# Four residual layers on 8-sample groups: layer 1 of each half beside layers 2 and 3 of the half before it

## The chip, the core and the metric

The kernel runs on one core of one Trainium2 chip. The metric is device time in microseconds. Before the change three runs took 21915.61, 21920.51 and 21940.25 us (median 21920.51).

## What is computed

The input `x` is (512, 16, 64, 64) in float32. Four residual layers follow one another, each on a group normalisation of `x` (two channels to a group):

```python
x = x + _L0(_gn(x))   # attend-infer: correlate each 64x64 frame with a 28x28 digit (VALID), softmax, two small
                      # dense layers -> where; cut a 28x28 digit by cubic interpolation at where; dense layers ->
                      # what; decode a digit; place it back into the frame at where
x = x + _L1(_gn(x))   # rfft2, complex 3x3 convolution over the frequencies, irfft2
x = x + _L2(_gn(x))   # real 3x3 convolution, last row and column zeroed
x = x + _L3(_gn(x))   # two gates: relu(sign(<u, sum v>)) * u and the same for v
```

`_gn` takes mean and variance of each sample and pair of channels over 2 x 64 x 64 values. A sample is independent of all others.

## The kernel before

The batch is cut into 64 groups of 8 samples. Layer 0 works on a whole group, layers 1 to 3 on its two halves of 4 samples. Every engine has an order of its own, written out by hand: `turn(g, a)` in each engine's block runs layers 1 to 3 of both halves of group `g`, and sets the pieces of layer 0 of the next group `a = g + 1` between them (`first`: in the even half, `second`: in the odd half). 63 such turns form the loop; layer 0 of group 0 stands alone ahead of them, the last group's turn has no layer 0.

One half's work, in order: `normalise(t, i, 1)` and the fold (lines 918 to 963), the DFT `half_freq` (L1255), a store to `zs` and a load back in another layout (L389, L395), the mixing matmuls `half_mix` (L1274), a store to `ys` and a load back (L402, L407), `half_inverse` (L1284 to L1291, DVE adds at L978), `normalise(t, i, 2)`, the round trip over `xs` (L416, L419), `half_conv2` (L1303 to L1305), the round trip over `y2s` (L425, L429), `half_layer3` (L991, `normalise(t, i, 3)`), `half_gate` (L1313, L1008, L1011), `half_turn` (L1321) and the output store (L438). Each step needs the one before it. One buffer `work`, one `bsmall`, and PSUM banks 4 to 7 serve all of these steps; layer 0 has banks 0 to 3, `cut`, `frm`, `small` and `big`.

Layer 0 of a group: load (L320), `layer0_norm` (L804 to L818), 12 copies into `cut` and a shifted copy by DMA (L826, L326, L327), the correlation in four chunks of 15 matmuls (L1076), softmax (L834 to L845, L521), `where` (L1093 to L1107), the profiles (L860 to L885), the cut (L1139), the digits (L1158), `what` (L1167 to L1198), the decoded digit's trip over `ds` (L379, L383), the placing (L1209, L914) and the sum into `x1` (L1224, L1238). SP issues every DMA of the kernel, in one order; POOL has one multiplication per group (L496).

Of the kernel before, what the change touches and what calls it, by code (L numbers as in the profile page):

```python
# [15 lines left out]
F32 = mybir.dt.float32  # L16
# [26 lines left out]
B_LINKS = 19  # L43
# [8 lines left out]
    "vector_link": LINKS, "xd_loaded": 32, "xd_copied": 1, "conv": 4, "conv_copied": 4, "conv_max": 1, "max_turned": 1,  # L52
# [8 lines left out]
    "dec_sig": 1, "dec_stored": 16, "digit_loaded": 64, "aa": 4, "aa_copied": 4, "x1": 8, "x1_copied": 8,  # L61
}

HALF_SIGNALS = {
    "b_squares": 3, "b_sums": 3, "b_variance": 3, "b_deviation": 3, "b_stats": 3, "b_scales": 3, "b_xn_ready": 3, "b_xn_rest": 3,
    "b_link": B_LINKS, "moments": 1, "dft": 5, "dft_copied": 5, "z_stored": 64, "v_loaded": 32,
    "mixed": 5, "mixed_copied": 5, "y_stored": 32, "y_loaded": 64, "corr": 1, "corr_copied": 1, "idft": 4,
    "x2_ready": 4, "xn2_stored": 32, "edge_cleared": 1, "v2_loaded": 16, "conv2": 6, "conv2_copied": 6,
# [5 lines left out]
def constants():  # L74
# [32 lines left out]
    sel = np.zeros((2, 8, 2, SH, 8, 2, SH, 32))  # L107
    for a in range(8):
        for t in range(SH):
            for par in range(2):  # L110
                rows = 2 * np.arange(32) + par
                sel[0, a, 0, t, a, par, t] = 1
                sel[0, a, 1, t, a, par, t] = np.cos(th)[rows]
                sel[1, a, 0, t, a, par, t] = np.sin(th)[rows]
    k["sel"] = sel.reshape(128, 2048)
# [12 lines left out]
def layouts(a):  # L128
# [19 lines left out]
    w["where_w1"] = t.reshape(CM, XS, 2 * HID + 1)  # L148
# [21 lines left out]
    t = np.zeros((HID + 1, 4, D * D), np.float32)  # L170
# [22 lines left out]
    for ky in range(3):  # L193
        for kx in range(3):
# [7 lines left out]
PERSIST = ["toep", "where_w1", "where_w2", "where_wloc", "where_bloc", "what_w1", "what_b1",  # L202
           "what_w2", "what_b2", "what_wloc", "what_bloc", "dec_w1", "dec_b1", "dec_w2", "dec_b2", "dec_w3",
# [3 lines left out]
def program(nc, x, out, src, groups=GROUPS):  # L207
    ctx = ExitStack()
    with ctx:
# [84 lines left out]
        def _(sp):  # L294
# [1130 lines left out]
```

## Time and profile before

| | |
|---|---|
| median of 3 runs | 21920.51 us |
| the profiled execution: its time, its span | 21914.35 us, 21912.6 us |
| busy: PE, DVE, ACT, POOL | 12807.0, 9587.5, 6091.1, 358.0 us |
| mean granted TensorE clock | 0.755 of full speed |
| share of DMA in the 16 engines' span | 46.8% |
| one even half (10106 to 10272): PE, DVE, ACT busy, clock | 100.44, 81.32, 38.55 of 166 us, 0.77 |
| one odd half (10272 to 10444): PE, DVE, ACT busy, clock | 99.36, 68.14, 56.95 of 172 us, 0.73 |
| chain that ended last, by engine | DMA 32%, PE 32%, DVE 18%, issue 6%, ACT 6%, SP's queue 5% |
| first group's layer 0 ends; last group's turn begins | 323.2 us, 21589.0 us |

How to read it: the span is the time from the first to the last instruction of one profiled execution. Busy times of engines overlap, so their sum says nothing of the span. The chain that ended last is followed back from the last instruction, at each step to what released it. A line such as L501 is that of a helper (`copy`); the names beside it tell which copy it is.

### The profile page before, as it was taken

Reading aid. Unit: us, or ns where it says so; the run is one execution under the profiler, and the core shown is the slowest. Engines: PE = TensorE matmul, PEld = TensorE weight load, DVE = VectorE, ACT = ScalarE, POOL = GpSimd, SP = SyncE. Lnnn points to the kernel's source line nnn. Section 1 sums busy time; section 2 is a strip of 40 time slices with the busy share of each in tenths; the row PEclk is TensorE's granted clock in tenths of the full one; section 3 lists DMA queues with packets and bytes.
Section 4 is the critical chain, followed back from the end, with each engine's and each line's share of the span. In section 5 each row is a group of like instructions: output and inputs, shape, how many; then the busy total and the mean of one; then the engine's idle time right before and its main releaser. Section 6 shows DMA issues by size and latency. Waiting matters only on the chain.

```text
span 21912.6 us, 261312 instructions
## 1 busy us (share of the span) xinstructions
PE 12807.0 (58%) x105344; PEld 8069.7 (37%) x105344; DVE 9587.5 (44%) x11034; ACT 6091.1 (28%) x12350; POOL 358.0 (2%) x73
## 2 busy tenths in 40 slices
PE   4565566555655665556656655566556555665564
PEld 2333333333333333333333333333333333333332
DVE  3444444444344444444444444444444444444443
ACT  1222222322222223222222222222322222223222
POOL 0000000000000000000000000000000000000000
PEclk8777777777777777777777777777777777777776
DMA  3444545444445454454454444544544445444443
GB/s 75 105 103 95 109 95 108 100 102 105 101 97 107 97 108 99 101 106 99 99 108 97 104 101 97 111 97 100 106 100 104 101 97 111 97 100 105 101 104 82
DMA packets 2526010, 2208.87 MB, mean 101 GB/s; under 512 B 1262273, under 2 KB 2409040, under 8 KB 2426296
## 3 DMA queue, kind: packets, MB, share of 16 engines
q1 hardware_dynamic: 2525070, 2193.59, 46.8%
q8 instruction: 927, 15.19, 0.3%
q14 instruction: 13, 0.10, 0.0%
HBM read 1335.69 MB, written 719.30 MB: 94 GB/s over the span
## 4 chain that ended last, share of the span: by engine, by line
DMA 32%; PE 32%; DVE 18%; issue 6%; ACT 6%; SPq 5%; ACTq 0%; DVEq 0%
DMA work<-zs 9%; DMA ys<-fcb 6%; DMA work<-y2s 4%; DVE work L944 4%; DMA work<-ys 4%; PE PS L1274 4%; DMA y2s<-work 3%; PE PS L1255 3%; ACT cut L501 3%; DVE work L943 3%; PE PS L1303 3%; PE PS L1305 3%; PE PS L1304 3%; PE PS L1313 3%; PE PS L1289 3%
## 5 line engine op out<-in xcount | busy, mean ns | idle before, releaser
L1076 PE MATMUL PS<-cut,t_toep 128*111 128x416 f32 x7680 | 3002.7, 549 | 705.8 <-DMA cut<-cut 705.8
L1076 PEld LDWEIGHTS PS<-cut,t_toep 128*111 128x111 f32 x7680 | 1374.0, 181 | 2221.8 <-issue 1501.5
L978 DVE TENSOR_TENSOR x<-x,PS 128x256 f32<-128x256 f32 x1024 | 385.8, 419 | 3324.6 <-PE PS L1291 3324.6
L501 ACT ACTIVATE work<-PS 96x504 f32<-96x504 f32 (+4 forms) x1920 | 1009.7, 555 | 2798.3 <-PE PS L1305 1894.1
L1274 PE MATMUL PS<-work,mix_w 128*64 128x68 f32 x16384 | 783.2, 271 | 1402.2 <-DMA work<-zs 1402.2
L1255 PE MATMUL PS<-work,t_dft 128*128 128x469 f32 (+1 forms) x1280 | 759.0, 759 | 1237.5 <-DVE work L963 1237.5
L991 DVE SCALAR_TENSOR_TENSOR x<-work,t_live,x 128x2048 f32<-128x2048 f32 x128 | 301.0, 2351 | 2529.4 <-DMA work<-y2s 2529.4
L501 ACT ACTIVATE cut<-PS 32x112 f32<-32x112 f32 (+1 forms) x2560 | 986.8, 385 | 1048.0 <-PE PS L1139 980.2
L1274 PEld LDWEIGHTS PS<-work,mix_w 128*64 128x64 f32 x16384 | 740.2, 182 | 1438.9 <-issue 1356.5
L501 ACT ACTIVATE fcb<-PS 128x476 f32<-128x476 f32 (+2 forms) x896 | 604.9, 675 | 2366.4 <-PE PS L1274 1795.8
L615 ACT ACTIVATE work<-x,bsmall 128x64 f32<-128x64 f32 x3072 | 1066.7, 446 | 248.8 <-DVE bsmall L936 248.8
L944 DVE TENSOR_TENSOR work<-work,bsmall 128x1536 f32<-128x1536 f32 x384 | 1083.0, 2820 | 13.3
L602 ACT ACTIVATE work<-x 128x2048 f32<-128x2048 f32 x256 | 489.2, 1911 | 1651.1 <-DVE x L991 1349.5
L1139 PE MATMUL PS<-cut,frm 64*64 64x28 f32 x16384 | 610.7, 237 | 570.8 <-DMA cut<-pt 559.7
L1255 PEld LDWEIGHTS PS<-work,t_dft 128*128 128x128 f32 x1280 | 342.4, 280 | 1617.6 <-DVE work L963 1255.0
L1167 PE MATMUL PS<-cut,t_what_w 128*100 128x128 f32 x3584 | 566.3, 336 | 609.8 <-DVE cut L896 609.8
L891 DVE TENSOR_TENSOR cut<-cut,small 128x896 f32<-128x896 f32 x64 | 69.9, 1093 | 1841.5 <-DMA small<-rnt 1841.5
L923 DVE TENSOR_REDUCE bsmall<-work 128x32 f32<-128x2048 f32 x384 | 875.2, 2279 | 0.0
L943 DVE TENSOR_TENSOR work<-x,bsmall 128x1536 f32<-128x1536 f32 x384 | 817.4, 2129 | 10.9
L1139 PEld LDWEIGHTS PS<-cut,frm 64*64 64x64 f32 x16384 | 596.6, 158 | 591.1 <-issue 586.6
L1303 PE MATMUL PS<-work,t_l_taps 128*96 128x512 f32 (+1 forms) x1536 | 737.6, 562 | 124.2 <-DMA work<-xs 124.2
L1313 PE MATMUL PS<-work,t_halves 128*128 128x512 f32 x1024 | 610.5, 751 | 302.7 <-DVE work L1001 301.1
(165 smaller groups left out, 20018.8 us busy)
## 6 DMA issues: line engine op xcount, KB each, us to landing
work<-zs SPq DMA_DIRECT2D x256, 1139.0 KB, 12.4
work<-xs SPq DMA_DIRECT2D x128, 1408.0 KB, 6.9
ys<-fcb SPq DMA_DIRECT2D x256, 578.0 KB, 7.9
cut<-cut SPq DMA_DIRECT2D x128, 1056.0 KB, 9.5
y2s<-work SPq DMA_DIRECT2D x128, 1056.0 KB, 5.6
raw<-x_dram SPq DMA_DIRECT2D x1024, 128.0 KB, 2.8
frm<-pd SPq DMA_DIRECT2D x512, 256.0 KB, 7.6
cut<-rnd SPq DMA_DIRECT2D x512, 256.0 KB, 9.9
```

What stands on the lines that cost most here:

```text
L501: return nc.scalar.activation(o, i, ACT.Copy)
L615: ins = nc.scalar.activation(view(work, XNB + frames * p + (1 if step > 1 else N) * s_, (step, 64)), half(i, 512 * p + 64 * s_, (1, 64)), ...
L923: nc.vector.tensor_reduce(view(bsmall, BST + pairs, (1, pairs)), view(work, SQ, (64, pairs), (1, 64)), AX, ALU.add).then_inc(on["b_sums"], 1)
L943: blink(nc.vector.tensor_tensor(dst, source, wide(BRS), ALU.mult), t)
L944: nc.vector.tensor_tensor(dst, dst, wide(BNM), ALU.add).then_inc(on["b_xn_ready"], 1)
L1076: ins = mm(bank(j, 0, CM, 0, (XS, 32), (1, XS)), view(tab["toep"], CM * e, (1, CM)), view(cut, 1 + FS * 32 * j + XP * (PAIRED[e] % 3) + PA ...
L1139: ins = mm(bank(2 * (t4 % 2) + u, 64 * u, 64 * u + 64, 28 * j, (1, D)), rows(frm, 64 * u, 64 * u + 64, 64 * (8 * s_ + 4 * q2 + r), (1, 64) ...
L1255: mm(bank(4 + k % 4, 0, 128, 0, (1, w)), tab["dft"][:, :], view(work, XNB + 7 * NA * k, (1, w)), start=True, stop=True).then_inc(on["dft"], 1)
L1274: ins = mm(o, l, row(r_), start=j == 0 and m == 0, stop=m == len(terms) - 1 and n1 > 0, skip_group_check=True)
L1289: mm(bank(4 + k, 0, 128, 256 * j, (1, 256)), tab["idft"][:, :], view(work, YK + 2 * SH * NH * (2 * k + j), (NH, 2 * SH), (1, 32)), start=j ...
L1303: mm(bank(b, 0, 96, 0, (1, N * m)), tap(1), view(work, v, (1, N * m)), start=True, stop=False, skip_group_check=True)
L1313: mm(bank(4 + k, 0, 128, 0, (1, 512)), tab["halves"][:, :], view(work, PRODS + 512 * k, (1, 512)), start=True, stop=True).then_inc(on["gat ...
```

## The change

It sets layer 1 of half `u` beside layers 2 and 3 of half `u - 1`. A turn is now one half (`turn(g, a, i, ahead, behind)`); there are 129 of them, the first with layer 1 alone (`behind=False`), the last with layers 2 and 3 alone. Layer 1 gets its own buffers (`wa`, `asmall`, `msmall`), semaphores and PSUM banks 4 and 5; layers 2 and 3 keep `work`, `bsmall` and banks 6 and 7. So each has two banks where there were four, and waits for the reader of a bank from the third piece on. `x1` has three slots of 256 columns instead of two: layer 1 reads slot `i` and writes slot `2 * i`.

Of layer 0, the load, the normalisation and chunks 0 to 2 of the correlation stand in the even turn; chunk 3 and all the rest, from the softmax to `x1`, in the odd turn. `cut` is smaller: two chunks' worth of frames at a time, so that the copies for chunks 2 and 3 wait for the matmuls of chunks 0 and 1, and every chunk has its own shifted copy by DMA. The correlation's result stands in `cut` instead of `fcb`. The tables `where_w1` and `dec_w3` share one buffer `wbig`, into which each is loaded anew in every group (1.1 and 1.4 MB).

All DMAs of layer 0 move from SP's queue to POOL's; SP keeps those of layers 1 to 3. The selector matmul of `half_inverse` runs on 32 rows instead of 128, after a copy of two columns by ACT (`columns`). One product of 2048 columns in the fold becomes two of 1024.

```diff
-    half = lambda i, off, *d: view(x1, 256 * i + off, *d)      # x1: 4096 columns, now 8 * 768
 @block.sync
+            def turn(g, i, ahead, behind):
...
+                if behind:
+                    half_columns(t)
+                if ahead:
+                    half_windows(u)
+                    half_windows_back(u)
+                if behind:
+                    half_back(t)
+                if ahead:
+                    half_mixed(u)
+                if behind:
+                    half_out(t)
 @block.gpsimd
+            def turn_even(a):
+                layer0_load(a, False)
+                layer0_where_w(a)
+                layer0_copies(a, 0)
+                layer0_copies(a, 1)
+                layer0_copies(a, 2)
+            def turn_odd(a):
+                layer0_copies(a, 3)
+                layer0_profiles(a)
+                layer0_profiles_back(a, 0)
+                layer0_norms(a)
+                layer0_profiles_back(a, 1)
+                layer0_dec_w(a)
+                layer0_norms_back(a)
+                layer0_rec(a)
+                layer0_rec_norms(a)
+                layer0_wrx(a)
+                layer0_digit(a)
 @block.vector
+            def turn(g, a, i, ahead, behind):
...
+                if behind:
+                    second_norm(t, slot, 2)
+                if ahead:
+                    first_norm(u, i)
+                if first:
+                    layer0_norm(a)
+                    layer0_copies(a, 0)
+                    layer0_copies(a, 1)
+                if second:
+                    layer0_max(a)
+                    layer0_diag(a)
+                    layer0_shift(a)
+                if behind:
+                    second_edge(t)
+                if second:
+                    layer0_where(a)
+                if behind:
+                    second_layer3(t, slot)
+                if second:
+                    layer0_profiles(a)
+                if ahead:
+                    first_inverse(u, i)
+                if first:
+                    layer0_copies(a, 2)
+                if second:
+                    layer0_cut_norms(a)
+                if behind:
+                    second_gate(t, slot)
+                if first:
+                    layer0_copies(a, 3)
+                if second:
+                    layer0_digits(a)
+                    layer0_what(a)
+                    layer0_dec(a)
+                    layer0_aa(a)
 @block.tensor
-            def layer0_conv(a, first, last):
+            def layer0_conv(a, j):
+                pe.wait_ge(on[f"xd_loaded_{j}"], a * 16 + 16)
...
+            def turn(g, a, i, ahead, behind):
...
+                if first:
+                    layer0_stats(a)
...
+                if behind:
+                    second_conv2(t)
...
+                if ahead:
+                    first_mix(u)
+                if behind:
+                    second_stats(t, 3)
+                if first:
+                    layer0_conv(a, 0)
+                    layer0_conv(a, 1)
+                if second:
+                    layer0_profiles(a)
+                    layer0_norms(a)
+                if ahead:
+                    first_inverse(u)
+                if second:
+                    layer0_cut(a, 0, 4)
+                if behind:
+                    second_gate(t)
+                if first:
+                    layer0_conv(a, 2)
+                if second:
+                    layer0_digits(a, 0)
+                    layer0_digits(a, 2)
+                if behind:
+                    second_turn(t, slot)
+                if second:
+                    layer0_what(a)
...
```

On ACT the piece around the mixing's copies (`fcb<-PS`) moves. In the even half before it reads:

```order
L507 ISA
L508 ACTIVATE frm<-raw 128x4096
L509 REGISTER_ALU
L511 ACTIVATE small<-small 128x32
L501 ACTIVATE fcb<-PS 128x68x7 x4
L501 ACTIVATE fcb<-PS 128x68x6
L639 REGISTER_ALU
L501 ACTIVATE bsmall<-PS 128x128
L645 ISA
L646 ACTIVATE work<-x 128x512
```

In the changed kernel, in the even turn (L551 is the helper `copy`, L674 and L682 are the square root and the rest of layer 3's normalisation):

```order
L714 REGISTER_ALU
L551 ACTIVATE work<-PS 96x4x63
L720 ACTIVATE work<-x 128x2048
L551 ACTIVATE fcb<-PS 128x68x7 x4
L551 ACTIVATE fcb<-PS 128x68x6
L672 REGISTER_ALU
L674 ACTIVATE bsmall<-bsmall 128x32
L682 ACTIVATE work<-x,bsmall 128x64 x8
L566 ISA
```

The square of layer 3's input (L720), which waits for the load back from `y2s`, now stands ahead of the mixing's copies.

On PE the end of the odd half changes. Before, `what` (L1174 to L1198) stands behind layer 2's convolution and ahead of layer 3's statistics:

```order
L1304 MATMUL PS<-work,t_l_taps 96x4x63
L1305 MATMUL PS<-work,t_l_taps 96x4x63
L1174 MATMUL PS<-big,t_what_w 100x128 x8
L1181 MATMUL PS<-big,t_what_wloc 10x8 x2
L1185 MATMUL PS<-big,t_dec_w 100x8 x2
L1190 MATMUL PS<-big,t_dec_w 100x8 x8
L1198 MATMUL PS<-t_dec_w,d 8x392 x8
L1245 REGISTER_ALU
L1246 MATMUL PS<-bsmall,t_ones 128x64
```

In the changed kernel all of layer 0 from the digits (L1265) on stands behind layer 3's gate sums (L1432):

```order
L1432 MATMUL PS<-work,t_halves 128x512 x4
L1254 REGISTER_ALU
L1265 MATMUL PS<-cut 32x28 x128
L1442 MATMUL PS<-t_ident,x 128x128 x16
L1274 MATMUL PS<-cut,t_what_w 100x128 x28
L1281 MATMUL PS<-big,t_what_w 100x128 x8
L1288 MATMUL PS<-big,t_what_wloc 10x8 x2
L1292 MATMUL PS<-big,t_dec_w 100x8 x2
L1297 MATMUL PS<-big,t_dec_w 100x8 x8
L1307 MATMUL PS<-wbig,d 8x392 x8
```

Nothing of layers 1 to 3 is left beside `what` (L1274 to L1307) there but the transposes of L1442.

SP's queue in the odd half held, from the load for layer 2 on:

```order
L419 DMA work<-xs 128x11x256
L363 REGISTER_ALU
L367 DMA frm<-pd 32x32x64 x8
L422 ISA
L424 REGISTER_ALU
L425 DMA y2s<-work 96x11x256
L426 ISA
L429 DMA work<-y2s 64x2048 x2
L375 DMA cut<-rnd 32x2048 x8
L379 DMA ds<-cut 8x784
L383 DMA digit<-ds 28x8x28 x4
```

POOL's queue in the odd turn of the changed kernel ends with (L515 is its multiplication):

```order
L481 DMA cut<-rnt 32x896
L482 DMA small<-rnt 28x128
L491 DMA frm<-pd 32x32x64 x8
L499 DMA cut<-rnd 32x2048 x8
L511 ISA
L515 TENSOR_TENSOR frm<-frm,cut 128x2048
L504 DMA ds<-cut 8x784
L508 DMA digit<-ds 28x8x28 x4
```

The digit's trip (L504, L508) now stands behind the multiplication in the same queue.

## Rows read from the trace of the kernel before

**Rows 1.** Timeline of DVE: start us, us, engine line op out<-in xcount [idle before].
```profile
10106.36 2.29 DVE L921 TENSOR_REDUCE bsmall<-x 128x32 f32<-128x2048 f32 x1 [2.48 <-ACT x L501]
...
10125.87 0.18 DVE L963 SCALAR_TENSOR_TENSOR work<-bsmall 128x32 f32<-128x32 f32 x1
...
10202.25 1.76 DVE L944 TENSOR_TENSOR work<-work,bsmall 128x1536 f32<-128x1536 f32 x1
...
10444.07 2.29 DVE L921 TENSOR_REDUCE bsmall<-x 128x32 f32<-128x2048 f32 x1 [1.74 <-ACT x L501]
```

**Rows 2.** Timeline of PE in the same group.
```profile
10154.17 0.48 PE L1274 MATMUL PS<-work,mix_w 128*64 128x68 f32 x2 [12.47 <-DMA work<-zs]
...
10184.65 0.52 PE L1284 MATMUL PS<-t_idft,work 128*64 128x128 f32 x4 [1.27 <-DMA work<-ys]
...
10198.22 0.43 PE L1246 MATMUL PS<-bsmall,t_ones 128*128 128x64 f32 x2 [0.87 <-DVE bsmall L923]
...
10217.29 1.10 PE L1303 MATMUL PS<-work,t_l_taps 128*96 128x512 f32 x2 [1.57 <-DMA work<-xs]
...
10332.11 5.79 PE L1139 MATMUL PS<-cut,frm 64*64 64x28 f32 x192
...
10348.86 0.71 PE L1284 MATMUL PS<-t_idft,work 128*64 128x128 f32 x4 [10.97 <-DMA work<-ys]
```

**Rows 3.** Timeline of ACT in the same group.
```profile
10132.15 0.85 ACT L501 ACTIVATE work<-PS 128x469 f32<-128x469 f32 x2 [0.39 <-PE PS L1255]
...
10156.88 0.61 ACT L501 ACTIVATE fcb<-PS 128x476 f32<-128x476 f32 x1 [14.03 <-PE PS L1274]
```

**Rows 4.** Timeline of DVE, layer 0's normalisation and copies, layer 3's start.
```profile
10136.53 4.42 DVE L806 TENSOR_REDUCE small<-frm 128x32 f32<-128x4096 f32 x1 [1.94 <-ACT frm L508]
...
10152.42 6.72 DVE L826 COPY cut<-frm 64x704 f32<-64x704 f32 x12
...
10245.75 2.35 DVE L991 SCALAR_TENSOR_TENSOR x<-work,t_live,x 128x2048 f32<-128x2048 f32 x1 [28.32 <-DMA work<-y2s]
```

**Rows 5.** Timeline of SP's queue in the same group.
```profile
10161.58 6.27 SPq L402 DMA_DIRECT2D ys<-fcb  x2
...
10332.79 1.38 SPq L402 DMA_DIRECT2D ys<-fcb  x2
...
10379.26 15.53 SPq L367 DMA_DIRECT2D frm<-pd  x8
```

**Rows 6.** DMA issues: out<-in queue op xcount, KB each, median us to landing.
```profile
cut<-cut SPq DMA_DIRECT2D x128, 1056.0 KB, 9.5
...
cut<-rnd SPq DMA_DIRECT2D x512, 256.0 KB, 9.9
```

**Rows 7.** Timeline of the first group's layer 0, which runs alone.
```profile
164.18 46.38 PE L1076 MATMUL PS<-cut,t_toep 128*111 128x416 f32 x120 [29.65 <-DMA cut<-cut]
...
215.87 0.77 PE L1087 MATMUL PS<-small,t_ones 128*111 128x128 f32 x2 [0.69 <-DVE small L840]
...
233.31 0.36 DVE L860 TENSOR_SCALAR fcb<-small 128x384 f32<-128x384 f32 x1 [1.24 <-ACT small L535]
...
244.87 0.27 ACT L501 ACTIVATE big<-PS 56x128 f32<-56x128 f32 x1 [5.80 <-PE PS L1123]
...
263.31 3.83 PE L1158 MATMUL PS<-cut 64*32 64x28 f32 x128 [1.40 <-ACT cut L501]
...
278.17 9.14 PE L1167 MATMUL PS<-cut,t_what_w 128*100 128x128 f32 x56 [4.87 <-DVE cut L896]
...
304.99 0.56 DVE L908 TENSOR_SCALAR cut<-cut 8x784 f32<-8x784 f32 x1 [13.27 <-ACT cut L592]
...
320.67 0.37 PE L1238 MATMUL PS<-cut,frm 32*64 32x64 f32 x15 [1.17 <-issue]
```

**Rows 8.** Timeline of POOL and DVE where POOL multiplies.
```profile
10425.16 5.60 POOL L496 TENSOR_TENSOR frm<-frm,cut 128x2048 f32<-128x2048 f32 x1 [332.85 <-DMA cut<-rnd]
...
10426.43 5.94 DVE L944 TENSOR_TENSOR work<-work,bsmall 128x1536 f32<-128x1536 f32 x1
```

More of the change, by code:

```diff
@@ L310, in _ @@
             sp.wait_ge(mixing, SETUP)
-            def layer0_load(a, first):
-                b0 = a * S if first else sp.snap(a * S)
-                for s in range(S):
-                    if not first and s % 4 == 0:
-                        sp.wait_ge(on["x1"], a * per["x1"] - 4 + s)
-                        passed(sp)
-                    for u in range(2):
-                        d = x[bass.ds(b0 + s, 1), 8 * u:8 * u + 8].rearrange("s c n m -> n (s c) m")
-                        sp.dma_start(rows(raw, 64 * u, 64 * u + 64, 512 * s, (64, 8), (1, 64)), d).then_inc(on["raw_loaded"], 16)
@@ L488, in _, with layer0_load @@
             nc.gpsimd.memset(view(small, NX, (1, FR)), 0.0).then_inc(cleared, 1)
-            nc.gpsimd.memset(view(cut, FR * FS, (1, 8)), 0.0).then_inc(cleared, 1)
+            nc.gpsimd.memset(cut[:, 904:5896], 0.0).then_inc(cleared, 1)
             nc.gpsimd.memset(view(frm, 4096, (1, 2)), 0.0).then_inc(cleared, 1)
             nc.gpsimd.sem_inc(on["out_stored"], 16)
-            with pool.Fori(0, groups) as a:
+            def layer0_load(a, first):
+                b0 = a * S if first else pool.snap(a * S)
+                for s in range(S):
+                    if not first and s % 4 == 0:
+                        pool.wait_ge(on["x1"], a * per["x1"] - 4 + s)
+                        passed(pool)
+                    for u in range(2):
+                        d = x[bass.ds(b0 + s, 1), 8 * u:8 * u + 8].rearrange("s c n m -> n (s c) m")
+                        pool.dma_start(rows(raw, 64 * u, 64 * u + 64, 512 * s, (64, 8), (1, 64)), d).then_inc(on["raw_loaded"], 16)
@@ L1038, in _ @@
             layer0_norm(0)
-            layer0_copies(0)
+            for q in range(4):
+                layer0_copies(0, q)
             layer0_max(0)
@@ L1062, in _ @@
             pe.wait_ge(cleared, 5)
-            fc = lambda X: rows(fcb, 0, CM, FR * X, (1, FR))
+            fc = lambda X: rows(cut, 0, CM, FC + FR * X, (1, FR))
             def layer0_stats(a):
@@ L1385, in _ @@
             layer0_stats(0)
-            layer0_conv(0, 0, 4 * TAPS)
+            for j in range(4):
+                layer0_conv(0, j)
             layer0_max(0)
```

854 lines of the change are left out of this document (438 added, 416 removed).

## Prediction

> **What bounds the kernel now.** I read the busy shares and the chain that ended last, then the timelines of one group in the middle of the loop. No engine is full: in a half of 166 or 172 us PE is busy 100 us at most. The chain is one third DMA, one third PE, one fifth DVE: it is the latency of one dependent sequence, layers 1, 2 and 3 of a half, that sets the time. A group takes 10444.07 - 10106.36 = 337.7 us [rows 1], and 63 of those make 21275 of the 21913 us. So the question is how long a group is when two such sequences run side by side and layer 0 is laid anew between them.
>
> **Working.** I lay out each new turn. Zero is PE's statistics matmul for layer 2 of the half behind; only what ends last is carried on. First the pieces both turns share. Layer 2's normalisation ends 5.8 us after that matmul (10198.22 to 10204.01) [rows 1, 2]. Layer 1's, with the fold, takes 19.7 us (10106.36 to 10126.05) [rows 1]: 25.5. The DFT and its copies end at 10133.00, 6.9 later [rows 3]: 32.4. From layer 2's first matmul over its copies and the `y2s` round trip to layer 3's first add it is 28.5 us (10217.29 to 10245.75) [rows 2, 4]. The mixing's copies take 4.7 (10156.88 to 10161.58), the `ys` round trip 16.1 where nothing else is on the queues (10332.79 to 10348.86) [rows 2, 3, 5], the inverse 11.3 (10184.65 to 10198.22 less one 2.3 us sum) [rows 2].
>
> *Even turn.* Layer 0's second sum ends 8.0 after the DFT's copies (10133.00 to 10140.95): 40.4; conv2 waits for its statistics on PE and starts at 41. Layer 3's add starts at 41 + 28.5 = 69.5; I add 2 for the two shifted copies that POOL sends meanwhile: 71.5. Then 2.4 for the add [rows 4], 1.9 for the square on ACT, 4.7 for the mixing's copies, which now stand behind that square: 80.5. The mixing's input had long been there (32.4 + 21.2 = 53.6, from 10133.00 to 10154.17) [rows 2, 3]. `ys` is back at 96.6, but PE first does two chunks of correlation, each 46.38 / 4 = 11.6 [rows 7]: 103.7. Inverse, with its small copy: 115.4. Three copies by DVE, 6.72 / 12 each [rows 4]: 117.1. The shifted copy takes 9.5 us at 1056 KB [rows 6]; it is half as large now, I take 7: 124.1. Chunk 2: 135.7. Transposes and their copies: 3. **Even turn: 139 us.** The layer-0 load is hidden while POOL gives out its 16 DMAs in under 28 us, 1.75 us each.
>
> *Odd turn.* Chunk 3 hides under the normalisation. Its copy, the maximum and the spread take 6.1 (210.56 to 216.64) [rows 7]: 38.5. Then 28.5, 2.4, 1.9 and 4.7: 76.0. Layer 3's normalisation and products, 9 (5.8 as layer 2's, 3.2 for a table load and the products): 85.0. The profiles and norms, 11.8 (233.31 to 245.14) [rows 7]: 96.8; `ys` is back at 92.1 and hidden. PE's share of the inverse, 10: 106.8. The cut is 5.8 us for three quarters [rows 2], so 8: 114.8. Now layer 0's norms come by eight POOL DMAs. The trace shows no DMA issued by POOL: below stand SP's 1.38 / 2 = 0.7 us for one of few pieces and 15.53 / 8 = 1.9 for those of 1024 pieces [rows 5], above POOL's only long instruction, 5.6 us [rows 8]. I take 0.9 for small ones and SP's 1.9 for the large, nearest to SP's because the transfers set SP's pace there. So 7.2 and 2.9 to land: 124.9, and 4.8 for the product (1.1) and layer 3's four gates (3.7), which stand behind it on DVE: 129.7. From the first digit matmul, a microsecond before, to `what` it is 14.9 (263.31 to 278.17): 143.7, and from `what` to the last matmul of `x1` 42.9 (278.17 to 321.04) [rows 7]: 186.6. POOL adds 2.5 over SP's issues of the digit's trip. Its multiplication comes late: `what_h1` at 152.8, eight issues 7.2, landing 9.9 [rows 6], 5.6 for itself: 175.5, while the digit is decoded at 171.1 (27.4 from `what` to 305.55 [rows 7]) and its trip stands behind it: 4.4 more. **Odd turn: 193.5 us.**
>
> A group: 139 + 193.5 = 332.5, 5.2 less than now: 63 x 5.2 = 328 us. At the end stand two turns without layer 0 of 105 each (32.4, 28.5, 2.4, 1.9, 4.7, 16.1 and 10 as above, 9 for gates, sum and transposes) and one with layers 2 and 3 alone of 81 (10198.22 to 10217.29, 28.5, and the 33.6 us that the span has behind its last L991): 291 where 323.6 stand, -33; the first group's layer 0, with POOL's issues, +8: -25 in all. 21914 - 353 = **21560 us**, against a profiled execution of 21914.35 that lies 6 us under the median, 1.6% faster. Where did the overlap go? The tail from `what` to `x1`, 43 us, lay under layer 2 and 3 of the same half; now nothing is beside it, and every wait of PE in the even turn is filled with chunks that the inverse waits for. Two PSUM banks instead of four I cost at nothing: a bank's reader (0.6 us [rows 3]) is shorter than its writer in each piece, and if it were not, the price is a fraction of a microsecond for each of the some 20 pieces. The two table loads into `wbig` have 25 us and more before their readers.
>
> On POOL's handovers the Trainium skill, page DMA: Bandwidth & Descriptors, Latency and other measured facts, gives about 1 us to the first byte for a software-generated DMA and 0.6 for SP's. As an estimate by that page, five handovers on the odd path add 2 us a group, 126 us in all; no row here shows it.
>
> **Rivals.**
> (1) *POOL is slow at the pieces; slower than before.* A load of layer 0 has 512 pieces, a `frm<-pd` 1024. Take 2.8 and 5.6 us, the row's upper bound. Even: loading starts with `x1` at -0.5 and lands at -0.5 + 16 x 2.8 + 5 = 49.3, 17 us late, and all of layers 2 and 3 stands behind it on DVE and PE: 156. Odd: the eight large ones run from 122 to 166.8, then 7.2, 9.9 and 5.6: 189.5; from the decoded digit to `x1` it is 15.5 [rows 7] and 2.5: 207.5. A group of 363.5, **23510 us**. It decides from 1.75 us a load, or 3.9 us a large one. For it: POOL and DVE are seen to hold each other up, 5.94 us instead of 1.76 for the same DVE product while POOL multiplies [rows 1, 8]. Against it: SP's 0.7 to 1.9. Chance 0.26. The Trainium skill, page SBUF — State Buffer, SBUF: two separate sides, says that POOL cannot write descriptors while DVE runs in a mode that takes their shared port; by that rule the issues would stretch under DVE's copies, which is this rival's direction.
> (2) *Transfers collide; slower.* SP's and POOL's queues now run at once. Before, where the shifted copies met the `ys` trip, it took 23.1 instead of 16.1 (10161.58 to 10184.65), its issue 6.27 instead of 1.38 [rows 2, 5]. If the trips on the path stretch so, the even turn gains 5, the odd turn 12: 349.5, **22630 us**. Against it: most trips have slack (22 us for `zs`, 7 and 5 for `ys`). Chance 0.15. The rule that the issuing queues share the same 16 engines and interleave (the Trainium skill, page DMA: Bandwidth & Descriptors, Issuing engines are not separate DMA queues) points to it.
> (3) *POOL issues at half of what I take*, 0.4 us. The norms come 3.9 sooner, 2.5 and 4.4 fall away, 0.5 in the even turn: 321, **20840 us**. Chance 0.14.
> (4) *Nothing is won*: a few waits I missed, 5 us a group in all, eat the gain: 21914. Chance 0.07.
>
> **Numbers.** My forecast has 0.38, for a band of 21200 to 21850 of its own (issues of 0.5 to 1.2 us, the contention term 0 to 4). A measurement of this kernel tells 0.2% (44 us) from no change. Faster: 0.38 + 0.14 = 0.52; same 0.07; slower 0.26 + 0.15 = 0.41. The range runs from 20900, which leaves out the lower half of (3), to 23450, which leaves out the upper half of (1).
>
> **What would show it.** Turns of unequal length, near 139 and 193; in the odd one PE idle between `what` and `x1` with DVE and ACT idle too; in the even one PE's idle time ahead of the third chunk ended by the DMA `cut<-cut`, and none ended by `raw`; mixing copies right behind ACT's square (L720). POOL's issue rows at 0.9 and 1.9 us. It is wrong if issues of `raw` take over 1.75 us, if `ys` or `y2s` trips grow by more than 3 us, or if the even turn is over 150.

## The result and the profile after

The changed kernel takes 22376.42 us (median of 4 runs, 22352.46 to 22412.42) against 21928.31 us of the kernel before in the same session: a ratio of 1.0206, 95% interval 1.0188 to 1.0223. It is slower by 2.1%; the forecast was 1.6% faster. The time lies inside the predicted range, on the side of the rivals (1) and (2), and neither of them is what happened.

The page of the changed kernel: busy times, then the chain that ended last, by engine.

```profile
PE 14365.9 (64%) x105088; PEld 8698.1 (39%) x105088; DVE 9402.0 (42%) x11162; ACT 5982.9 (27%) x12352; POOL 2668.5 (12%) x3912
...
PE 51%; DVE 20%; DMA 11%; ACT 8%; issue 8%; POOL 1%; SPq 0%; POOLq 0%; DVEq 0%; ACTq 0%
```

DMA's share of the chain fell from 32% to 11% and PE's rose from 32% to 51%: the two sequences do run side by side, and the waits for transfers went as forecast. But PE is busy 1559 us longer than before (12807.0), with as good as the same matmuls (105088 against 105344), and the granted clock is 0.724 against 0.755.

From the first to the last of 64 digits placed (L1318, 243.39 to 22034.25) it is 21790.9 us, 345.9 a group, against 337.5 before (L1209, 310.36 to 21572.40) and 332.5 forecast. Here is PE in one group, with the same zero as in the prediction, the statistics of layer 2 (L1361 on `msmall`). The group shown, 348.2 us, is 2.3 above the mean. Even turn, 141.0 us (forecast 139):

```profile
10269.22 0.68 PE L1361 MATMUL PS<-msmall,t_ones 128*128 128x64 f32 x2 [4.34 <-issue]
...
10309.52 1.97 PE L1420 MATMUL PS<-work,t_l_taps 128*96 128x512 f32 x2
...
10347.18 4.35 PE L1389 MATMUL PS<-wa,mix_w 128*64 128x68 f32 x72 [18.23 <-ACT fcb L551]
...
10352.61 22.55 PE L1181 MATMUL PS<-cut,t_toep 128*111 128x416 f32 x60
10376.42 0.46 PE L1399 MATMUL PS<-t_idft,asmall 128*128 128x128 f32 x2 [1.26 <-ACT asmall L551]
...
10393.84 12.95 PE L1181 MATMUL PS<-cut,t_toep 128*111 128x416 f32 x30 [0.91 <-DMA cut<-cut]
...
10410.20 0.43 PE L1361 MATMUL PS<-msmall,t_ones 128*128 128x64 f32 x2 [0.77 <-ACT work L551]
```

Odd turn, 207.2 us (forecast 193.5):

```profile
10420.90 13.02 PE L1181 MATMUL PS<-cut,t_toep 128*111 128x416 f32 x30
...
10481.75 4.35 PE L1389 MATMUL PS<-wa,mix_w 128*64 128x68 f32 x72 [7.31 <-ACT fcb L551]
...
10499.57 1.09 PE L1220 MATMUL PS<-t_ident,small 128*96 128x128 f32 x4 [12.74 <-DVE small L936]
...
10507.83 0.77 PE L1399 MATMUL PS<-t_idft,asmall 128*128 128x128 f32 x2 [0.78 <-ACT asmall L551]
10508.97 2.07 PE L1405 MATMUL PS<-wa,t_idft 128*128 128x256 f32 x4 [0.37 <-ACT asmall L551]
10510.97 2.07 PE L1407 MATMUL PS<-t_sel,asmall 32*128 32x512 f32 x2
...
10524.99 13.86 PE L1246 MATMUL PS<-cut,frm 64*64 64x28 f32 x256
...
10547.33 3.70 PE L1432 MATMUL PS<-work,t_halves 128*128 128x512 f32 x4 [4.77 <-DVE work L1094]
...
10567.62 8.10 PE L1274 MATMUL PS<-cut,t_what_w 128*100 128x128 f32 x56
...
10602.91 6.65 PE L1318 MATMUL PS<-frm,digit 128*128 128x256 f32 x16 [8.83 <-DMA digit<-ds]
...
10611.43 1.59 PE L1347 MATMUL PS<-cut,frm 32*64 32x64 f32 x128
10617.40 0.68 PE L1361 MATMUL PS<-msmall,t_ones 128*128 128x64 f32 x2 [4.38 <-issue]
```

The inverse begins at 10507.83, 97.6 us into the odd turn, where the forecast has 96.8; what differs before it nearly cancels. Then the inverse takes 17.2 us instead of 10, the cut 13.86 instead of 8, and at the end PE stands 4.4 us behind the last matmul of `x1` with "issue" as the reason. A pair of the inverse's matmuls of 512 columns (L1407) takes 2.07 us in this turn and 1.12 in the even one. POOL, the part of the change I feared most, is quick (the row of DVE among its rows is read further down):

```profile
10265.74 5.43 POOL L425 DMA_DIRECT2D raw<-x_dram  x8 [12.52 <-PE PS L1347]
...
10320.45 3.34 DVE L895 COPY cut<-frm 64x704 f32<-64x704 f32 x6
...
10322.83 1.07 POOL L432 DMA_DIRECT2D cut<-cut  x1 [39.73 <-DVE cut L895]
10324.43 0.51 POOL L432 DMA_DIRECT2D cut<-cut  x1 [0.53 <-issue]
...
10543.55 6.25 POOL L491 DMA_DIRECT2D frm<-pd  x8
10576.31 3.90 POOL L499 DMA_DIRECT2D cut<-rnd  x8 [26.51 <-PE PS L1274]
10588.73 4.50 POOL L515 TENSOR_TENSOR frm<-frm,cut 128x2048 f32<-128x2048 f32 x1 [8.53 <-DMA cut<-rnd]
```

0.68 us for one DMA of a load, 0.51 for most shifted copies, 0.78 for one of `frm<-pd` and 0.49 for one of `cut<-rnd`.

The granted clock (PEclk) in three stretches of that odd turn: the wait ahead of the inverse, the inverse, the cut.

```profile
core 0: us, PE busy (x) PEld busy (x) DVE busy (x) ACT busy (x) POOL busy (x), PEclk, DMA share, GB/s
10486.80:10507.80 21.00, 3.48 (x14) 2.55 (x13) 14.88 (x31) 5.71 (x14) 3.78 (x6) 0.56 0.61 140
10507.80:10525.00 17.20, 16.80 (x27) 7.20 (x28) 4.32 (x9) 2.17 (x4) 2.19 (x5) 0.50 0.73 177
10525.00:10538.80 13.80, 13.80 (x258) 13.74 (x257) 1.44 (x3) 3.86 (x7) 0.00 (x0) 0.50 0.01 2
```

PE is busy 30.6 of 31 us in the inverse and the cut, and is granted 0.50 all the same, the 1.2 GHz level. In the kernel before, the 1.2 GHz matmuls at the start of the inverse give way to 2.4 GHz at the end of its first piece, and it is done in 9.8 us (10348.86 [rows 2] to 10358.64):

```profile
10351.82 1.72 PE L1291 MATMUL PS<-t_sel,bsmall 128*128 128x512 f32 x2
10353.38 1.03 PE L1289 MATMUL PS<-work,t_idft 128*128 128x256 f32 x4
```

### The profile page after: what moved, and what is told of

Its sections match the earlier page's. It is cut to its first block, busy times and chain, and to the rows that moved or that the text cites. A ratio compares the mean times of both kernels' runs of the same rounds, so it can differ in the third digit from the quotient of the medians.

```text
span 22370.2 us, 262898 instructions
## 1 busy us (share of the span) xinstructions
PE 14365.9 (64%) x105088; PEld 8698.1 (39%) x105088; DVE 9402.0 (42%) x11162; ACT 5982.9 (27%) x12352; POOL 2668.5 (12%) x3912
## 4 chain that ended last, share of the span: by engine, by line
PE 51%; DVE 20%; DMA 11%; ACT 8%; issue 8%; POOL 1%; SPq 0%; POOLq 0%; DVEq 0%; ACTq 0%
PE PS L1181 10%; DMA y2s<-work 4%; PE PS L1246 4%; DMA work<-y2s 4%; PE PS L1407 4%; PE PS L1405 4%; PE PS L1420 3%; PE PS L1421 3%; PE PS L1422 3%; PE PS L1370 3%; ACT cut L551 3%; PE PS L1389 3%; PE PS L1307 2%; PE PS L1274 2%; PE PS L1318 2%
## 5 line engine op out<-in xcount | busy, mean ns | idle before, releaser
L551 ACT ACTIVATE cut<-PS 32x112 f32<-32x112 f32 (+2 forms) x2816 | 1214.9, 431 | 3773.7 <-PE PS L1181 2308.6
L1389 PE MATMUL PS<-wa,mix_w 128*64 128x68 f32 x16384 | 834.8, 279 | 1697.8 <-ACT fcb L551 1670.8
L1389 PEld LDWEIGHTS PS<-wa,mix_w 128*64 128x64 f32 x16384 | 776.5, 188 | 1750.7 <-ACT fcb L551 1689.3
L1370 PE MATMUL PS<-wa,t_dft 128*128 128x469 f32 (+1 forms) x1280 | 634.8, 648 | 1054.3 <-DVE wa L1020 1054.3
L551 ACT ACTIVATE work<-PS 96x504 f32<-96x504 f32 (+2 forms) x1280 | 710.5, 570 | 1488.0 <-PE PS L1422 1370.2
L1432 PE MATMUL PS<-work,t_halves 128*128 128x512 f32 x1024 | 811.2, 939 | 394.5 <-DVE work L1094 387.3
L1405 PE MATMUL PS<-wa,t_idft 128*128 128x256 f32 x2048 | 881.0, 573 | 46.9 <-ACT asmall L551 46.9
L1407 PE MATMUL PS<-t_sel,asmall 32*128 32x512 f32 x1024 | 889.5, 962 | 0.0
L1420 PE MATMUL PS<-work,t_l_taps 128*96 128x512 f32 (+1 forms) x1536 | 857.6, 643 | 18.3 <-DMA work<-xs 18.3
L425 POOL DMA_DIRECT2D raw<-x_dram x1024 | 695.1, 687 | 1148.7 <-PE PS L1347 791.3
L1421 PE MATMUL PS<-work,t_l_taps 128*96 128x504 f32 (+1 forms) x1536 | 801.7, 606 | 0.0
L1318 PE MATMUL PS<-frm,digit 128*128 128x256 f32 x1024 | 424.3, 603 | 562.3 <-DMA digit<-ds 562.3
L551 ACT ACTIVATE wa<-PS 128x469 f32<-128x469 f32 (+1 forms) x640 | 334.3, 529 | 1641.4 <-PE PS L1370 1639.9
L1422 PE MATMUL PS<-work,t_l_taps 128*96 128x504 f32 (+1 forms) x1536 | 756.8, 576 | 0.0
```

Source lines behind the costliest of these rows:

```text
L551: return nc.scalar.activation(o, i, ACT.Copy)
L1318: ins = mm(bank(k, 0, 128, 256 * j, (1, 256)), view(digit, 128 * s_, (1, 128)), view(frm, WRY + 256 * s_, (1, 256)), start=j == 0, stop=Tr ...
L1370: mm(bank(4 + k % 2, 0, 128, 0, (1, w)), tab["dft"][:, :], view(wa, XNB + 7 * NA * k, (1, w)), start=True, stop=True).then_inc(on["dft"], 1)
L1389: ins = mm(o, l, row(r_), start=j == 0 and m == 0, stop=m == len(terms) - 1 and n1 > 0, skip_group_check=True)
L1405: mm(bank(4 + k % 2, 0, 128, 256 * j, (1, 256)), tab["idft"][:, :], view(wa, YK + 2 * SH * NH * (2 * k + j), (NH, 2 * SH), (1, 32)), start ...
L1407: mm(bank(4 + k % 2, 0, 128, 0, (1, 512)), rows(asmall, 32 * k, 32 * k + 32, ES, (1, 128)), rows(tab["sel"], 32 * k, 32 * k + 32, 0, (1, 5 ...
```

## The experiments

**One edit on the selector.** What differs in the inverse is the selector matmul: 32 rows instead of 128.

```diff
-  rows(asmall, 32 * k, 32 * k + 32, ES, (1, 128)), rows(tab["sel"], 32 * k, 32 * k + 32, 0, (1, 512)),
+  view(asmall, ES, (1, 128)), tab["sel"][:, :],
```

> The selector matmul of the inverse (L1407) runs on all 128 rows again; the output of layer 1 is changed by that, the amount of work is not. In the odd turn of the changed kernel PE is busy without a break from the inverse on (10507.8) and its granted clock stays at 0.50 for 45 us; in the kernel before, with 128 rows, it rose to 1.00 some 4 us after the inverse began. Theory A (the 32-row selector is why the clock stays low): the odd turn's inverse falls from 17.2 to 11 or 12 us and the cut from 13.9 to about 8, some 12 us a group, 62 x 12 = 740: 21640 us. Theory B (what counts is that PE had little to do in the 21 us ahead of the inverse): the selector is no part of it, inverse 17 and cut 13.9 as now: 22376 us. Theory C (the mixed-in DMAs or DVE slow the matmuls, not the clock): also 22376, with the clock unchanged.

Measured: 21374.29 us, ratio 0.9734 (0.9718 to 0.9751), that is 1035 us less than the changed kernel (by the two ratios; 4.7% of the kernel before), from four matmuls a turn that do more arithmetic in the same number of columns. Theories B and C fall. The same three stretches:

```profile
10337.40:10358.30 20.90, 3.45 (x13) 2.55 (x13) 14.86 (x31) 5.62 (x14) 3.76 (x6) 0.54 0.61 137
10358.30:10368.30 10.00, 9.59 (x26) 5.95 (x26) 4.31 (x9) 2.17 (x4) 2.21 (x5) 0.76 1.03 234
10368.30:10376.00 7.70, 7.70 (x258) 7.61 (x257) 1.44 (x3) 3.86 (x7) 0.00 (x0) 1.00 0.37 104
```

The wait ahead is as empty as before (3.45 us busy of 20.9), the inverse starts at 0.50 as before, but now the clock comes up within it, the inverse takes 10.0 us and the cut 7.7 at 1.00. I had expected 740; a group is 16 us shorter, not 12. In the turns shown 13 of them are the inverse and the cut; 2.6 fall ahead of the inverse, which begins 95.0 us into the odd turn instead of 97.6, since layer 2's convolution and the mixing's matmuls get to the high clock sooner there.

**Filling the wait.** 17 matmuls that nobody reads stand in PE's waits ahead of the inverse, the selector as in the changed kernel.

```diff
                 if second:
+                    filler(14)
                     layer0_profiles(a)
+                    filler(3)
                     layer0_norms(a)
```

> 17 matmuls of 512 columns that nobody reads (bank 0, 128 rows) in PE's waits of the odd turn ahead of the inverse: 14 ahead of the profiles' transposes (idle 12.7 us there, they take 14 x 0.94 = 13 us at the low clock, 7 at the high one), 3 ahead of the norms' transpose. Theories A and B both say that the inverse then starts at the high clock: inverse 17.2 to 9 us, cut 13.9 to 8, 13 us a group saved: 21570 us. If the clock falls back all the same once the 32-row selectors run, the inverse gains some and the cut nothing: 22000. If the filler only delays the transposes (no clock effect): 22400.

Measured: 22025.09 us, ratio 1.0030 (1.0019 to 1.0042): 386 us less than the changed kernel by the ratios, 37% of what the selector gives. The stretches again:

```profile
10290.60:10311.00 20.40, 18.32 (x48) 8.08 (x47) 14.88 (x31) 5.75 (x14) 3.85 (x6) 0.92 0.61 140
10311.00:10320.30 9.30, 8.87 (x26) 4.17 (x26) 4.32 (x9) 2.17 (x4) 2.12 (x4) 1.00 1.05 239
10320.30:10331.70 11.40, 11.40 (x258) 11.30 (x257) 1.44 (x3) 3.86 (x7) 0.00 (x0) 0.63 0.29 81
```

The inverse now runs at 1.00 throughout (9.3 us), but the clock falls in the middle of the cut (0.63, 11.4 us), although PE did not pause. With 128 rows the same cut ran at 1.00 for its whole 7.7 us, so its tiles alone don't account for the fall. So a raised clock is not held by this sequence for long, and a low one is not lifted by it: the idle time ahead and the rows both count. The middle forecast (22000) was the right one.

**The same edit in the kernel before**, to see whether the effect needs the new order at all.

```diff
-  view(bsmall, ES, (1, 128)), view(tab["sel"], 512 * k, (1, 512)), start=False
+  rows(bsmall, 32 * k, 32 * k + 32, ES, (1, 128)), rows(tab["sel"], 32 * k, 32 * k + 32, 512 * k, (1, 512)), start=False
```

> The kernel before with its selector matmul (L1291) on 32 rows instead of 128, nothing else; the output of layer 1 is changed by that, the number of matmuls and their columns are not. Theory A (matmuls on 32 rows don't lift the clock, whichever kernel they stand in): both inverses of a group fall back to or stay at 0.50 and take 16 to 17 us instead of 11.3, the cut behind the odd one 10 instead of 5.8: 15 us a group, 950 us, 22850 us, a ratio near 1.04. Rival (the clock hangs in the changed kernel on where its inverse stands, and the rows matter only there): below 1.005.

Measured: 22773.32 us, ratio 1.0377 (1.0356 to 1.0397). PE in an even half of it:

```profile
10244.33 0.52 PE L1284 MATMUL PS<-t_idft,work 128*64 128x128 f32 x4 [1.20 <-DMA work<-ys]
...
10254.94 2.07 PE L1291 MATMUL PS<-t_sel,bsmall 32*128 32x512 f32 x2
10256.94 2.08 PE L1289 MATMUL PS<-work,t_idft 128*128 128x256 f32 x4
...
10260.95 5.58 PE L1076 MATMUL PS<-cut,t_toep 128*111 128x416 f32 x8
```

From the inverse's first matmul to the correlation behind it it is 16.6 us, where it was 9.6 (10184.65 [rows 2] to 10194.23); in the odd half 17.1 against 9.8. Together 14 us a group, of which 13 show in the time. The cut's part of my expectation was wrong: 192 of its 256 matmuls stand ahead of the inverse there, and took 5.79 us as before.

**A selector of 128 rows that computes the same.** The four corrections go into four blocks of `fcb`, each in its 32 rows, the rest zero.

```diff
+                dve.wait_ge(on["y_stored"], t * per["y_stored"] + per["y_stored"])
+                nc.vector.memset(view(fcb, 0, (1, 512)), 0.0).then_inc(on["blocks_cleared"], 1)
...
-                copy(view(asmall, ES, (1, 128)), bank(4, 0, 128, 0, (1, 128))).then_inc(on["corr_copied"], 1)
+                act.wait_ge(on["blocks_cleared"], t * per["blocks_cleared"] + 1)
+                for k in range(4):
+                    ins = copy(rows(fcb, 32 * k, 32 * k + 32, 128 * k, (1, 128)), bank(4, 32 * k, 32 * k + 32, 0, (1, 128)))
+                ins.then_inc(on["corr_copied"], 1)
```

> The changed kernel with a 128-row selector matmul that computes the same as the 32-row one: ACT writes the corrections as four blocks of 32 rows into a cleared part of fcb, so that the other rows are zeros; the table stays as small as it is. Theory A: as with 128 rows and a changed output (ratio 0.973), plus three more small copies on ACT, 0.6 us a turn on the path, 63 x 1.2 = 75 us: 21450 us, ratio 0.977. Rival (zeros in the rows count as rows left out, because what matters is the arithmetic done): the clock stays low and the ratio is 1.02 or more.

Measured: 21589.39 us, ratio 0.9838 (0.9822 to 0.9854). Zeros in the added rows lift the clock too. The copies cost more than I said: 3.5 us a group instead of 1.2: the odd inverse takes 12.1 us instead of 10.0, of which 0.8 is the longer wait for the copies and the rest a clock that comes up later, and the even one 8.7 instead of 7.8.

**The loop's jump.** Two groups in one lap, in the changed kernel and in the one before.

```diff
-                with pe.Fori(1, groups - 1) as g:
-                    turn(g, pe.snap(g + 1), 0, True, True)
-                    turn(g, pe.snap(g + 1), 1, True, True)
+                with pe.Fori(0, (groups - 2) // 2) as p:
+                    for j in (1, 2):
+                        g = pe.snap(p * 2 + j)
+                        turn(g, pe.snap(g + 1), 0, True, True)
+                        turn(g, pe.snap(g + 1), 1, True, True)
```

> Two groups in one lap of the loop of SP, ACT, DVE and PE: the same instructions, 31 laps instead of 62. Theory D (the 4.4 us that PE stands still between x1's last matmul and the next statistics is the jump of the loop, on the path in the changed kernel and hidden beside other work in the one before): 31 x 4.4 = 136 us less, 22240 us. Rival (it waits there for DVE's or ACT's work, which the profile doesn't name): 22376 us, and the 4.4 us stand in every group.

> The kernel before with two groups in one lap of the loops of SP, ACT, DVE and PE: the same instructions, 31 laps fewer. Theory D (the jump is there hidden beside other work: PE's stands under DVE's sums, 2.5 us of idle time): ratio 1.000, within 30 us. Rival (the jump costs 4.4 us in either kernel): 31 x 4.4 = 136 us less, 0.994.

Measured: 22319.67 us, ratio 1.0156 (1.0139 to 1.0173) against the 1.0206 of the changed kernel, 110 us of the 136 expected; in the kernel before 21922.30 us, ratio 0.9990 (0.9980 to 1.0000). So the jump stands on the path after the change and beside other work before it. In the changed kernel 61 such waits ahead of L1361 hold 256 us, 4.2 each; with two groups in a lap 30 hold 124.

**The mixing's copies first on ACT.**

```diff
-                if behind:
-                    second_squares(t, slot)
                 if ahead:
                     first_mix(u)
                 if behind:
+                    second_squares(t, slot)
                     second_root(t, 3)
```

> ACT copies the mixing's results ahead of the square of layer 3's input, in both turns; nothing else is moved. With two banks the mixing's third piece waits for ACT's first copy, so 82 of its 138 matmuls stand behind layer 3's add: PE idle 18.2 us (even) and 7.3 us (odd) ended by fcb. Theory E (the order on ACT together with two banks costs time on the path): the statistics of layer 3 come 5 us sooner in the even turn and 2.6 to 3 in the odd turn, and all behind them: 8 us a group, 500 us: 21880 us. Rival (the chunks or the ys trip set the end anyway, or the ys trip now meets the y2s trip and both stretch): within 60 us of 22376.

> The same, and ACT copies the mixing's results ahead of the square of layer 3's input. With the 32-row selector this gave only 96 of the 500 us expected, while the even turn's inverse fell to the low clock (L1405 and L1407 at 2.07 us for a pair instead of 1.12). Theory E (the order is worth 5 us in the even turn and 3 in the odd one, and the clock took it): 500 us under the kernel with blocks alone, ratio 0.954. Rival (the order is worth nothing): 0.977.

Measured: 22320.74 us, ratio 1.0162 (1.0146 to 1.0179), and on top of the blocks 21433.67 us, 0.9767 (0.9751 to 0.9784): 96 and 155 us, not 500. Theory E is mostly wrong. With the 32-row selector the even turn lost its clock; chunks, then inverse:

```profile
10354.28 0.69 PE L1360 MATMUL PS<-bsmall,t_ones 128*128 128x64 f32 x2 [16.85 <-DVE bsmall L1052]
10354.76 24.27 PE L1180 MATMUL PS<-cut,t_toep 128*111 128x416 f32 x60
...
10385.79 2.07 PE L1406 MATMUL PS<-t_sel,asmall 32*128 32x512 f32 x2
```

The two chunks take 24.27 us instead of 22.55, since PE now stands idle for 16.9 us ahead of them, and a selector pair 2.07 instead of 1.12. With 128 rows the even turn is 141.5 us, as it was with the blocks alone (141.2):

```profile
10258.75 0.69 PE L1366 MATMUL PS<-bsmall,t_ones 128*128 128x64 f32 x2 [19.73 <-DVE bsmall L1058]
10259.23 23.73 PE L1186 MATMUL PS<-cut,t_toep 128*111 128x416 f32 x60
```

The statistics come only 2.4 us sooner: they wait for DVE's sums, which end 6.9 us after layer 3's add begins, whatever ACT does. The `y2s` trip grew by 2.0 us (17.3 against 15.3 from issue to add); why was not tried. And the chunks pay for the idle time at the low clock.

**A chunk into that idle time, and copies ahead of the inverse.**

```diff
# PE
+                if first:
+                    layer0_conv(a, 0)
                 if behind:
                     second_stats(t, 3)
                 if first:
-                    layer0_conv(a, 0)
                     layer0_conv(a, 1)
# DVE
+                if first:
+                    layer0_copies(a, 2)
                 if ahead:
                     first_inverse(u, i)
-                if first:
-                    layer0_copies(a, 2)
```

> The same again, and in the even turn PE does chunk 0 of the correlation ahead of layer 3's statistics, where it stands idle for 17 us, and DVE makes the copies for chunk 2 ahead of the inverse's sums. Theory F (the even turn's end is set by two chunks that wait for layer 3's statistics, and by a shifted copy of 4.2 us ahead of the third): the inverse starts 12 us sooner, chunk 2 waits for no DMA: 14 us a group, 880 us under the run with the mixing first: 20070 us, ratio 0.914. Rival (the ys trip, 16 us, then ends last ahead of the inverse, or the clock falls before it): half of it, 0.934.

Measured: 20339.51 us, ratio 0.9266 (0.9251 to 0.9282), 1094 us under the run before it instead of 880. PE:

```profile
10049.32 11.36 PE L1186 MATMUL PS<-cut,t_toep 128*111 128x416 f32 x30
10067.54 0.69 PE L1366 MATMUL PS<-bsmall,t_ones 128*128 128x64 f32 x2 [6.87 <-DVE bsmall L1058]
10068.02 12.54 PE L1186 MATMUL PS<-cut,t_toep 128*111 128x416 f32 x30
10081.82 0.46 PE L1404 MATMUL PS<-t_idft,asmall 128*128 128x128 f32 x2 [1.26 <-ACT asmall L551]
...
10096.31 3.86 PE L1186 MATMUL PS<-cut,t_toep 128*111 128x416 f32 x10
```

Chunk 0 stands where PE was idle, the inverse starts 14.3 us behind layer 3's statistics (25.5 before), and no DMA is waited for ahead of chunk 2. Theory F holds: 17.4 us a group instead of 14. The clock has no part in it: the inverse takes 10.3 us as before the edit, the two chunks 23.9 instead of 23.7.

**The profiles first in the odd turn** (`layer0_profiles` ahead of layer 3's add on DVE, with its totals split off and left behind; ahead of its square on ACT and of its statistics on PE):

```diff
                 if second:
                     layer0_where(a)
+                    layer0_profiles(a)
                 if behind:
                     second_layer3(t, slot)
                 if second:
-                    layer0_profiles(a)
+                    layer0_totals(a)
```

> On top of the run with the mixing and a chunk first (ratio 0.927): in the odd turn the profiles and their transposes stand ahead of layer 3's add (DVE), its square (ACT) and its statistics (PE); only the totals stay behind. There the profiles' inputs lie ready (10174.0) while DVE makes the profiles at 10193.5 only, behind layer 3's products. Theory G (the profiles' 4 us on DVE and the 4 us to their totals stand on the odd turn's path): 7 us a group, 440 us less, 19900 us, ratio 0.907. Rival (the ys trip, which ends at about 10195, is then last ahead of the inverse): at least 4 of the 7 us, 0.915.

Measured: 19990.66 us, ratio 0.9113 (0.9098 to 0.9129): 5.3 us a group of the 7. PE then waits 2.4 to 3.2 us ahead of the inverse for the `ys` load, as the rival said.

**Layer 2 begins in the odd tail.** In the odd turn, behind `dec` on every engine, stand the normalisation of layer 2 of the half just made and its `xs` trip; the even turn begins with layer 1, and layer 2's convolution stands ahead of the DFT.

```diff
# PE, odd turn
                     layer0_dec(a)
+                if i == 1:
+                    second_stats(u, 2)
                 if second:
                     layer0_dec_out(a)
# PE, even turn
-                if behind:
+                if i == 1:
                     second_stats(t, 2)
...
                 if ahead:
                     first_stats(u)
+                if behind and i == 0:
+                    second_conv2(t)
```

> On top of that, layer 2 of an odd half begins in the tail of its own odd turn: its normalisation and the xs trip stand beside what, dec and the digit's trip, where DVE and ACT are idle, and its convolution stands in the even turn between layer 1's statistics and the DFT (PE idle 14.6 us there). Theory H (in the odd tail nothing stands beside a chain of 43 us, and the even turn begins with 4.5 us for the loop's jump and 5.8 of normalisation ahead of layer 1's): even turn 18 to 20 us shorter, 1200 us less, ratio 0.853, 18700 us. Rival (PE becomes the bound of the even turn, or the work in the tail delays the digit): half of it, 0.88.

Measured: 19239.23 us, ratio 0.8769 (0.8754 to 0.8784): 12 us a group of the 18 to 20, near the rival's half (0.88). This kernel is 12.3% faster than the one before and 14% faster than the changed one. PE:

```profile
10037.15 5.54 PE L1352 MATMUL PS<-frm,digit 128*128 128x256 f32 x16 [10.97 <-DMA digit<-ds]
...
10050.70 3.28 PE L1367 MATMUL PS<-t_ident,raw 64*128 64x64 f32 x32 [4.54 <-issue]
...
10101.64 0.48 PE L1423 MATMUL PS<-wa,mix_w 128*64 128x68 f32 x2 [15.08 <-DMA wa<-zs]
```

The jump (4.54 us ahead of 10050.70) is still there; the digit is waited for 2.1 us longer than before (10.97); and the even turn now waits 15.08 us for the `zs` trip, which nothing covers any more: the latency that bounded the kernel before the change is back in one place.

**Its selector put back to 32 rows:**

> The best kernel so far (layer 2 begins in the odd tail, ratio 0.877) with the 32-row selector of the changed kernel put back; its three small copies and the clearing of the blocks go with it, which is 1 us a turn in its favour. Theory A: in the even turn two chunks stand ahead of the inverse and the clock stays high as in the changed kernel; in the odd turn PE waits 11 us and more ahead of the inverse, and inverse and cut fall back to 17 and 13.9 us: +15 - 2 = 13 us a group, +800 us, ratio 0.915. Rival (with PE denser than in the changed kernel, clock 0.79 against 0.72, the selector's rows no longer matter): 0.87.

Measured: 20200.53 us, ratio 0.9228 (0.9212 to 0.9243), 16 us a group more than with 128. Odd turn:

```profile
10104.71 0.76 PE L1427 MATMUL PS<-t_idft,asmall 128*128 128x128 f32 x2 [2.41 <-ACT asmall L563]
...
10115.86 2.07 PE L1435 MATMUL PS<-t_sel,asmall 32*128 32x512 f32 x2
...
10121.86 13.86 PE L1274 MATMUL PS<-cut,frm 64*64 64x28 f32 x256
```

2.07 us a pair and 13.86 us for the cut, as in the changed kernel, while in the even turns looked at, where the chunks stand ahead of the inverse, a pair takes 1.12. So the selector's rows cost as much in a schedule that is 12% faster than the kernel before.

## Why the prediction was wrong

The sign was wrong because one part of the change was left out of the sum: the selector matmul on 32 rows. The diff and my own text name it as an edit; the working carries only "the inverse, with its small copy", at the duration measured with 128 rows. Step by step, forecast and measured, in us behind the turn's zero:

- Layer 1's normalisation and fold 25.5, measured 25.7 in both turns; DFT and copies 32.4, measured 31.8 and 30.2; layer 0's sums 40.4, measured 39.8: right, but for 2.2 us in the odd turn.
- Even turn: layer 3's add 71.5, measured 73.1: layer 2's convolution takes 17.6 us to the store of `y2s` instead of 14.9, since its first matmuls run at 1.2 GHz (1.97 us a pair, L1420, where it was 1.10 or 1.02), which the 28.5 us from the kernel before don't hold; last mixing copy 80.5, measured 83.6. "Two PSUM banks I cost at nothing" was wrong: with two banks 82 of 138 mixing matmuls wait behind ACT's square (PE idle 18.23 us, then 5.0 us of matmuls where copies alone were counted), which is 1.5 us. Chunks 11.3 each, the DMA 4.2 instead of 7, chunk 2 12.95 instead of 11.6: 141.0 against 139.
- Odd turn: convolution of layer 2 at 36.0 (forecast 38.5), layer 3's add 66.7 (67.0), mixing copies 76.8 (76.0), norms 97.1 (96.8): the convolution began 2.5 us sooner than forecast and took 2.6 longer, from the same cause as in the even turn.
- **PE's share of the inverse 10: measured 17.2. The cut 8: measured 13.9.** With 128 rows they measured 10.0 and 7.7. This is the step that failed: 13 us in this turn, 16 a group and 1000 us in all.
- `frm` and norms by POOL: 10.1 forecast, 6.5 measured until the product starts (10545.37). POOL's issues cost 0.5 where I took 0.9 and 0.8 where I took 1.9, so rival (3)'s prices (half of 0.9 and of 1.9) are the nearer ones, and rival (1)'s (2.8 and 5.6) show nowhere; nor did the digit's trip queue behind the multiplication (the digit is decoded at 10595.52, the multiplication ends at 10593.23). 3.6 us of the sum went back here, and 4.4 between `what` and the end of `x1` (45.4 measured, 42.9 + 6.9 forecast); from the product to `what` 3.4 were lost again (22.3 against 18.8).
- **The loop's jump, 4.4 us, was not in the sum.** In the kernel before it is hidden; I moved the turn's beginning to a place where nothing hides it and did not look at the "issue" waits of PE.
- Ends: 21560 - 63 x 332.5 = 612 us forecast outside the 63 groups, 22370.2 - 21790.9 = 579.3 measured, 33 less. The first group's layer 0 gained, where 8 us of loss were forecast: its digit is placed at 243.39 instead of 310.36, for POOL issues its load at 6.20 us while SP still gives out the tables; SP began its own at 111.02. The last turns were under-costed: 121.5, 121.2 and 83.1 against 105, 105 and 81.

Together: (345.9 - 332.5) x 63 = 844, less 33 at the ends: 811 of the 816 us by which the forecast missed. With 128 rows the changed kernel's order measured 21374 us, 0.9% under the forecast. The overlap and the lengths of the turns up to the inverse were argued rightly; that the total comes so near is luck in part, for two errors, POOL too dear (8.0 us a group) and the jump left out (4.4, with 3.4 lost behind the product), nearly cancelled.

Rival (2) did not come: a `y2s` trip takes 15.2 us from issue to add in the even turn (10327.14 to 10342.34) and 13.2 in the odd one, against 13.6 and 13.3 before. POOL's loads issued beside DVE's sums (10276.53, three in 2.11 us) took 0.70 us each, those before them 0.68. Beside DVE's copies it is otherwise: the first shifted copy of an even turn is issued while DVE makes the copies for the next chunk (L895) and takes 1.07 us in 37 of 63 turns and 0.55 in the others; the second, issued behind them, takes 0.51. The Trainium skill, page SBUF — State Buffer, SBUF: two separate sides, says that POOL can't write descriptors while such a copy of DVE holds the port that both share; the trace agrees, and rival (1)'s cause is there, at half a microsecond in a turn. By the Trainium skill, page DMA: Bandwidth & Descriptors, Latency and other measured facts, a software-generated DMA takes about 1 us to its first byte and one of SP's 0.6, an estimate of 0.4 us more; the runs don't separate that from the rest of a trip.

## What to carry to other kernels

Cost every edit of a matmul twice: by its columns, and by what it does to the clock of the work around it. A matmul on fewer rows saved no time of its own here and, behind idle time of PE, nearly doubled that of the 256 matmuls of the cut behind it; if the granted clock stands at 0.50 while PE is busy, look at the shapes that run there and try one of them on all rows, with zeros if need be. When a sequence is laid beside another, look at where the loop's jump falls and let it fall where the engine waits anyway, as in the kernel before; and fill the longest idle time with work that else stands between a piece and its input: one chunk moved so, with the next copies on DVE, gave 17.4 us a group.

## What the runs showed of the hardware

- TensorE's granted clock stayed at 0.50 (1.2 GHz) for 31 us of all but unbroken matmuls, the inverse with a 32-row selector and the cut of 64 x 64 tiles; with the selector on 128 rows it came up to 1.00 (2.4 GHz) within the inverse. It did so with zeros in the added rows too. The rows decide in three schedules (1035, 827 and 1006 us); why they do, and whether it matters which 32 rows they are, was not tried. Fewer rows are not quicker at the high clock either: from one group of the inverse's matmuls to the next it is 1.06 us with 32 rows (the even turn of the changed kernel) and 0.86 with 128 (the same turn in the run with the one edit). The Trainium skill, page TensorE: Matmul & The Clock Gate, Part 1: The HAM clock gate, says that "the default state is throttled, and activity releases the throttle"; by that rule the clock would have come up in the changed kernel, where PE paused for 0.4 us in 31. The trace disagrees, and the one edit on the rows decides it.
- A jump of the loop costs PE 3.9 to 4.5 us between two matmuls in the changed kernel and those made from it. The Trainium skill, page Advanced Engine Details and Errata, Control Flow Timing, gives 0.05 us for a branch and 0.11 with a comparison; the measured pause is some forty times that, so the branch itself is not most of it. What is, was not tried.
- POOL issues a DMA of 512 pieces in 0.68 us and one of 1024 in 0.78; eight of the latter took it 6.25 us, and SP 15.53 in the kernel before [rows 5].
- A DMA issue of POOL took 1.07 us instead of 0.51 where it fell beside DVE's copies.
